# Cumulative gate sums as two 16-bit products on the gate's halves, and a weight split placed earlier in even steps

## The chip, the cores and the metric

The kernel runs on all 8 cores of one Trainium2 chip. Each core works on 4 of the 32 sequences (256 rows of 1024 features) and reads the same weights; nothing is exchanged between cores. The metric is the device time of the slowest core in microseconds (us).

## The reference, cut to what matters

The block makes h from a complex state-space kernel, adds an attention with two branches to it, and then a linear layer with low-rank experts. The change is in the linear branch of the attention. The gate g of a key head is the log-sigmoid of k over 16; the scan multiplies its state by exp(g) at every position:

```python
gs = jax.nn.log_sigmoid(g.astype(jnp.float32)) / GATE_NORM

def step(S, x):
    q_t, k_t, v_t, g_t = x
    S = S * jnp.exp(g_t)[..., None] + k_t[..., None] * v_t[..., None, :]
    return (S, jnp.einsum('bhk,bhkv->bhv', q_t, S))
...
o_ = 0.5 * y + 0.5 * o_lin
```

The kernel replaces the scan by products of 64 x 64 blocks, for which it needs the cumulative sums of the gate over the positions of a sequence. They come out of one product with a constant triangular matrix `cum`, whose entries are 0, 1/16 and -1/16. Their exponentials scale the queries (`eG`) and the keys (`eGn`).

## The kernel before

Five parts follow each other: the tokens' stage (to about 44 us), a layer norm (to 55), the attention (to about 267), the output projection with `Wo` (its first products lie between the last steps of the attention, the rest ends at about 305), and the last linear layer (to the end). Each engine has its instructions in an order written out by hand; engines wait for each other by semaphores, and within one engine a result that the next instruction reads is waited for as well.

**Steps and groups.** A group g (0 to 7) is one key head with its 4 query heads; its two tiles of 128 rows are the steps n = 2g and 2g + 1, so there are 16 steps. Work of different kinds runs with a lag: in step n, TensorE does the query projection of n, `transposes` and `scores` of n - 1, `p_transpose` of n - 2 and `values` of n - 3. `run` walks over the names in a list, one for even and one for odd steps; after each name it calls `beside`, in which weight work is put at a place (step, name).

**TensorE, even step:** `kvB` (second half of the key and value projection), `v` (`values`, L792), `qa` (first half of the query projection), `t` (`transposes`, from L728), `q5`, `pt`, `q6`, `qc`, `s` (`scores`, L765 to L775), `G` (`cumulate`, L758). Odd step: `v`, `qa`, `q5`, `q6`, `qc`, `t`, `pt`, `kvA`, `s`. Projections are three 16-bit products per 128 features (L695 to L697): weights and inputs are each split into a high and a low half. `transposes` of tile n waits, besides its inputs (`q_roped`, `q_decayed`, `k_roped`, `k_decayed`), for `o_copied` at n + 1 - `V_LAG` with `V_LAG` = 2, since one of the outputs of `values` shares bank 4 with its own output; that copy is the `o_copy` issued in the same step.

**ScalarE, even step:** `q_exp` (L810), `s_exp` (L825), `q_share` (L818, needs `qrs_ready` of VectorE's `q_recip`), `kv_copy` (L834), `gates` (L839 to L843, the log-sigmoid's parts), `o_copy` (L874), `t_copy` (L855 to L859), `k_exp` (L849), `decays` (L865, L866, which wait for the product `G_done`).

**VectorE, even step:** `q_max` (L893), `s_soft` (L922, and the score maximum L924), `q_recip` (L910), `q_rope` (L900 to L904), `q_decay` (L917, which needs `q_share`), `s_prob` (L928, L931), `k_rope` (L939 to L949; L949 makes `gate` and signals `gate_ready`), `k_tlow` (L953), `q_tlow` (L957), `pt_add` (L974). The odd step has `k_decay` (L963, L967) in place of `k_rope`.

**Weight halves.** `halves` looks at fp32 words in place as two 16-bit parts: the upper 16 bits as bf16, and the lower 16 bits as f16, into which the difference of the word and its high part is written (L550, 128 x 1536 elements for a quarter of a group's weights). The four quarters of group g are split in the steps n = 2(g - 1) and n + 1, at the places `(n, "sp")`, `(n, "pta")`, `(n + 1, "ss")` and `(n + 1, "sp")`, that is behind `s_prob`, `pt_add`, `s_soft` and `s_prob`. GpSimd does the same for the first seven `Wo` pieces (L610), two parts of 512 per step for the first 16 parts, each pair released by `kt_copied` (L953). At the start it casts the mask to bf16 (`constants_low`, L686).

Of the kernel before, what the change touches and what calls it, by code (L numbers as in the profile page):

```python
# [8 lines left out]
BF16 = mybir.dt.bfloat16  # L9
U16 = mybir.dt.uint16  # L10
ALU = mybir.AluOpType
# [5 lines left out]
P = 128  # L17
# [115 lines left out]
def positive(eng, sem, value):  # L133

    if value > 0:
        eng.wait_ge(sem, value)
# [355 lines left out]
def halves(words):  # L492

    high = words.bitcast(BF16).rearrange("p (n two) -> p two n", two=2)[:, 1, :]
    low = words.bitcast(F16).rearrange("p (n two) -> p two n", two=2)[:, 0, :]
    return high, low
# [129 lines left out]
def attention_stage(nc, io, m):  # L626
    sem, bank = m.sem, m.bank
    ident, rope, masks, cum, xh, xl = m.ident, m.rope, m.masks, m.cum, m.xh, m.xl
# [3 lines left out]
    kx, gate, Ek, eGn = (W.take(TILES, DH) for _ in range(4))  # L632
# [14 lines left out]
    G, KRP, KDP = KG[:, 0:TILES, :], KG[:, TILES, :], KG[:, TILES + 1, :]  # L647
    SC, PTP = bank[6][:, 0:4 * POS].rearrange("p (j t) -> p j t", j=4), bank[6][:, 0:H2 * P]
    LT = bank[6][:, 4 * POS:].rearrange("p (h t) -> p h t", h=GRP)
    OP = [bank[i][:, 0:GRP * POS].rearrange("p (h t) -> p h t", h=GRP) for i in (7, 4)]  # L650
    own = lambda b: slice(b * POS, (b + 1) * POS)

    kv_done, kv_copied, q_done = sem("kv_done"), sem("kv_copied"), sem("q_done")
    qmax_ready, q_read, qexp_done, q_roped, qrs_ready, q_decayed = (sem(n) for n in
# [3 lines left out]
    kabs_done, knegexp_done, kln_done, gate_ready, G_done, eG_done = (sem(n) for n in  # L658
        ("kabs_done", "knegexp_done", "kln_done", "gate_ready", "G_done", "eG_done"))
# [2 lines left out]
    sc_done, smax_ready, sexp_done, srs_ready, p_ready = (sem(n) for n in  # L662
        ("sc_done", "smax_ready", "sexp_done", "srs_ready", "p_ready"))
    pt_done, pt_copied, o_done, o_copied = (sem(n) for n in ("pt_done", "pt_copied", "o_done", "o_copied"))
    mask_ready, q_shared = sem("mask_ready"), sem("q_shared")

    m.kv_copied, m.q_done, m.o_copied, m.q_read, m.qexp_done, m.qt_copied, m.qt_low = (
        kv_copied, q_done, o_copied, q_read, qexp_done, qt_copied, qt_low)
# [14 lines left out]
    def constants_low(pool):  # L683

        pool.wait_ge(m.consts_in, 48)
        nc.gpsimd.tensor_copy(m.maskb[:], masks[:, 0, :]).then_inc(mask_ready, 1)  # L686

    def tensor(pe, beside):
        mm = nc.tensor.matmul
# [63 lines left out]

        def cumulate(g):
            pe.wait_ge(gate_ready, g + 1)
            positive(pe, eG_done, g)
            positive(pe, kt_copied, TILES * g)
            mm(G.rearrange("p t d -> p (t d)"), cum[:], gate[:].rearrange("p t d -> p (t d)"), start=True, stop=True,  # L758
               skip_group_check=True).then_inc(G_done, 1)

        def scores(n, p):
            if n == 0:
# [23 lines left out]
        def values(n, p):  # L786
# [4 lines left out]
            for b in range(2):  # L791
# [5 lines left out]
        run([("kvB", None), ("v", 3), ("qa", 0), ("t", 1), ("q5", 0), ("pt", 2), ("q6", 0), ("qc", 0), ("s", 1), ("G", None)],  # L797
            [("v", 3), ("qa", 0), ("q5", 0), ("q6", 0), ("qc", 0), ("t", 1), ("pt", 2), ("kvA", None), ("s", 1)],
            {"kvA": kv_first, "kvB": kv_second, "qa": q_first, "G": cumulate, "q5": q_fifth, "q6": q_sixth, "qc": q_last, "t": transposes,
             "s": scores, "pt": p_transpose, "v": values}, beside)  # L800

# [79 lines left out]
    def vector(dve, beside):  # L881
        v = nc.vector

        def rope_tab(table, dims):
            for _ in range(len(dims) - len(table.shape)):
                table = table.unsqueeze(1)
            return table.broadcast_to(dims)
# [45 lines left out]
        def k_rope(g):  # L933
            Kg = K[:, g % 2]
            k4 = Kg.rearrange("p t (x d) -> p t x d", x=2)
            dims = [P, TILES, 2, DH // 2]
            dve.wait_ge(kv_copied, g + 1)
            positive(dve, kexp_done, g)
            v.tensor_reduce(knb, Kg, X, ALU.max, negate=True).then_inc(kmax_ready, 1)  # L939
            positive(dve, k_roped, g)  # L940
            v.tensor_tensor(kt1[:], k4, rope_tab(cos, dims), ALU.mult)
            v.tensor_tensor(kt2[:, :, ::-1, :], k4, rope_tab(sines, dims), ALU.mult).then_inc(k_terms, 1)
            dve.wait_ge(k_terms, g + 1)
            positive(dve, t_done, TILES * (g - 1))
            v.tensor_tensor(KR[:, g % 2].rearrange("p t d -> p (t d)"), kt1[:].rearrange("p t x d -> p (t x d)"),
                            kt2[:].rearrange("p t x d -> p (t x d)"), ALU.add).then_inc(k_roped, 1)
            dve.wait_ge(kln_done, g + 1)
            positive(dve, G_done, g)
            v.scalar_tensor_tensor(gate, Kg, 0.0, kx, ALU.min, ALU.subtract).then_inc(gate_ready, 1)  # L949

        def k_tlow(n, p):
            dve.wait_ge(kt_high, n + 1)
# [17 lines left out]
        def pt_add(n, p):  # L970
# [6 lines left out]
        run([("qm", 1), ("ss", 2), ("qi", 1), ("qr", 1), ("qd", 1), ("sp", 2), ("kr", None), ("ktl", 1), ("qtl", 1), ("pta", 2)],  # L977
            [("qm", 1), ("ss", 2), ("qi", 1), ("qr", 1), ("kd", None), ("qd", 1), ("sp", 2), ("ktl", 1), ("qtl", 1), ("pta", 2)],
            {"kr": k_rope, "kd": k_decay, "qm": q_max, "qr": q_rope, "qd": q_decay, "qi": q_recip, "ktl": k_tlow, "qtl": q_tlow, "ss": s_soft,
             "sp": s_prob, "pta": pt_add}, beside)  # L980

    return dict(tensor=tensor, scalar=scalar, vector=vector, constants_low=constants_low)


# [213 lines left out]
def build(nc, io):  # L1198
    with ExitStack() as ctx:
        m = Names()  # L1200
# [14 lines left out]
        m.LB = halves(m.LB_words[:])  # L1215
        m.ident, m.rope, m.masks = m.sb("ident", [P, P]), m.sb("rope", [P, 3, DH // 2]), m.sb("masks", [P, 2, POS])
        m.identb, m.maskb = m.sb("ident_bf16", [P, P], BF16), m.sb("mask_bf16", [P, POS], BF16)
        m.cum, m.before, m.bias = m.sb("cum", [P, P]), m.sb("before", [P, NE, NE]), m.sb("bias", [P, HID])
        m.eps, m.halfpi = m.sb("eps", [P, 1]), m.sb("halfpi", [P, 1])
        m.bank = [ctx.enter_context(nc.psum_tensor(f"bank{i}", [P, HALF], F32)) for i in range(8)]  # L1220
# [5 lines left out]
        m.wo_used = m.sem("wo_used")  # L1226
        wts = weights_stage(nc, io, m)
        att = attention_stage(nc, io, m)
        wo = wo_weights_stage(nc, io, m)
        out = output_stage(nc, io, m, wo)  # L1230
# [2 lines left out]
        lows = {}  # L1233
        for g in range(1, KVH):
            n = (g - 1) * TILES
            for i, (step, name) in enumerate(((n, "sp"), (n, "pta"), (n + 1, "ss"), (n + 1, "sp"))):
                lows[step, name] = (g, i)
        wo_lows = {(STEPS, "pta"): [WO_POOL], (STEPS + 1, "pta"): [WO_POOL + 1]}

# [193 lines left out]
```

## Time and profile before

| What | us |
|---|---|
| Median of 3 runs | 339.49 (339.37 to 340.12) |
| The profiled execution as a whole | 341.34 |
| Its slowest core, first to last instruction (core 0) | 339.8 |
| The other cores | 336.7 to 338.0 |
| TensorE busy in core 0 | 296.1 (87%) |
| VectorE busy | 260.6 (77%) |
| ScalarE busy | 155.7 (46%) |
| GpSimd busy | 67.8 (20%) |

The profile is one execution on the slowest core. PE is TensorE's matmuls, PEld its weight loads (they run beside the matmuls), DVE VectorE, ACT ScalarE, POOL GpSimd. A line of a timeline has the start, the duration, the engine, the line of the kernel, the operation, the tiles with their shapes, the count, and in brackets the idle time ahead of it with what ended it by the profile ("issue": nothing that it shows). An fp32 matmul shows as two records, since it takes two passes, each with its own weight load. Durations of neighbours overlap: what an instruction takes of its engine is the distance to the next one's start.

The chain of work that ended last lies on TensorE for 77% of the span and on VectorE for 13%.

### The profile page before, as it was taken

How to read it: one execution, taken by the hardware profiler on the slowest of the kernel's cores; microseconds unless marked ns; L12 is line 12 of the kernel's file. 1: busy time of each engine (PE TensorE's matmuls, PEld its weight loads, DVE VectorE, ACT ScalarE, POOL GpSimd, SP SyncE). 2: the span in 40 equal slices, each digit the busy share in tenths (PEclk: the TensorE clock that was granted, in tenths of full speed). 3: DMA queues.
4: the chain of work that ended last, by engine and by line, in shares of the span. 5: the costliest groups of instructions: out<-in, count | busy, mean ns of one | idle time of the engine just before them, and what ended most of it. 6: DMA issues, size and time to landing. Idle time of an engine off the chain costs nothing.

```text
span 339.8 us, 5728 instructions; the slowest of 8 cores (336.7 to 339.8 us)
## 1 busy us (share of the span) xinstructions
PE 296.1 (87%) x2016; PEld 170.9 (50%) x2041; DVE 260.6 (77%) x456; ACT 155.7 (46%) x556; POOL 67.8 (20%) x59
## 2 busy tenths in 40 slices
PE   1406548999999999999999999999899999999995
PEld 0106536657555566475575565654444444444542
DVE  3899976587997989989979979875735899748241
ACT  2836235347557657656665775576632200003100
POOL 0167990000031420422220000213321000000220
PEclk9999855999999999999999999999999999999999
DMA  6999910009999037055083090280455992000003
GB/s 147 309 261 308 329 74 0 2 0 255 311 355 308 13 88 285 0 152 223 0 249 125 13 343 17 85 288 1 142 231 163 315 280 110 0 1 2 0 2 123
DMA packets 10620, 50.19 MB, mean 148 GB/s; under 512 B 1696, under 2 KB 2432, under 8 KB 8544
## 3 DMA queue, kind: packets, MB, share of 16 engines
q1 hardware_dynamic: 10336, 49.42, 45.0%
q10 hardware_dynamic: 256, 0.40, 0.7%
q8 instruction: 17, 0.28, 0.3%
q14 instruction: 11, 0.09, 0.1%
HBM read 48.77 MB, written 1.05 MB: 147 GB/s over the span
## 4 chain that ended last, share of the span: by engine, by line
PE 77%; DVE 13%; issue 4%; ACT 3%; DMA 2%; SPq 0%; DVEq 0%
PE bank L1031 16%; PE bank L696 12%; PE bank L697 12%; PE bank L695 11%; PE bank L792 3%; PE bank L775 3%; DVE group L550 3%; PE bank L1066 2%; PE bank L1067 2%; PE bank L1068 2%; PE bank L733 2%; PE bank L731 2%; DMA ident_bf<-in_ident_bf 2%; PE bank L773 2%; DVE base_parts L325 1%
## 5 line engine op out<-in xcount | busy, mean ns | idle before, releaser
L696 PE MATMUL bank<-group,x_high 128*128 128x256 f16 (+1 forms) x256 | 85.8, 335 | 2.3 <-issue 2.2
L697 PE MATMUL bank<-group,x_low 128*128 128x256 bf16 (+1 forms) x256 | 85.6, 334 | 0.0
L695 PE MATMUL bank<-group,x_high 128*128 128x256 bf16 (+1 forms) x241 | 80.0, 332 | 0.7 <-DVE x_low L482 0.7
L550 DVE TENSOR_TENSOR group<-group 128x1536 f16<-128x1536 f32 (+1 forms) x38 | 72.8, 1938 | 0.0
L610 POOL TENSOR_TENSOR base_parts<-base_parts 128x512 f16<-128x512 f32 x16 | 21.5, 1368 | 101.2 <-DVE work L953 57.6
L695 PEld LDWEIGHTS bank<-group,x_high 128*128 128x128 f16 x256 | 24.9, 97 | 23.4 <-issue 8.1
L697 PEld LDWEIGHTS bank<-group,x_low 128*128 128x128 f16 x256 | 24.8, 97 | 19.3
L1031 PE MATMUL bank<-group,oT 128*128 128x512 f16 (+1 forms) x141 | 33.0, 387 | 0.2
L696 PEld LDWEIGHTS bank<-group,x_high 128*128 128x128 f16 x256 | 24.9, 97 | 15.4
L810 ACT ACTIVATE work<-bank,work 128x128 f32<-128x128 f32 x64 | 22.7, 374 | 11.6 <-issue 10.6
L245 PE MATMUL bank<-base_parts,work 64*64 64x64 f32 x256 | 10.4, 250 | 19.4 <-DVE base_parts L325 19.4
L1031 PE MATMUL bank<-base_parts,oT 128*128 128x512 f16 (+1 forms) x108 | 26.0, 387 | 0.5 <-issue 0.3
L610 POOL TENSOR_TENSOR group<-group 128x512 f16<-128x512 f32 x12 | 12.2, 1043 | 70.6 <-DVE work L953 70.6
L825 ACT ACTIVATE work<-bank,work 128x64 f32<-128x64 f32 x64 | 19.4, 330 | 9.9 <-DVE work L924 9.9
L1031 PEld LDWEIGHTS bank<-group,oT 128*128 128x128 bf16 x144 | 13.7, 96 | 18.3 <-issue 0.3
L818 ACT ACTIVATE work<-work 128x128 f32<-128x128 f32 x64 | 20.7, 422 | 0.2 <-DVE work L910 0.2
L859 ACT ACTIVATE work<-bank 128x512 f16<-128x512 f32 (+1 forms) x32 | 17.4, 595 | 6.8 <-PE bank L733 6.8
L245 PEld LDWEIGHTS bank<-base_parts,work 64*64 64x64 f32 x256 | 9.9, 163 | 20.6 <-issue 20.6
L1126 POOL TENSOR_TENSOR h_rows<-h_rows,bias 128x1024 f32<-128x1024 f32 x2 | 4.8, 2394 | 67.3 <-DVE work L1167 67.3
L1031 PEld LDWEIGHTS bank<-base_parts,oT 128*128 128x128 bf16 x112 | 10.4, 96 | 14.5 <-issue 1.4
L1084 ACT ACTIVATE work<-work,eps 128x1 f32<-128x1 f32 x2 | 0.6, 294 | 37.0 <-DVE work L1113 37.0
L610 DVE TENSOR_TENSOR group<-group 128x2048 f16<-128x2048 f32 x6 | 15.7, 2702 | 0.0
(187 smaller groups left out, 543.3 us busy)
## 6 DMA issues: line engine op xcount, KB each, us to landing
group<-in_wqkv SPq DMA_DIRECT2D x32, 768.0 KB, 11.7
group<-in_wo SPq DMA_DIRECT2D x9, 1024.0 KB, 10.3
base_parts<-in_wo SPq DMA_DIRECT2D x7, 1024.0 KB, 16.4
group<-in_base SPq DMA_DIRECT2D x8, 512.0 KB, 5.4
out_rows<-h_rows SPq DMA_DIRECT2D x4, 256.0 KB, 2.1
ag<-in_ag SPq DMA_DIRECT2D x1, 544.0 KB, 24.2
bias<-in_base_b SPq DMA_DIRECT2D x1, 512.0 KB, 15.6
lb<-in_lb SPq DMA_DIRECT2D x1, 512.0 KB, 24.4
```

The source lines that it names most:

```text
L245: last = nc.tensor.matmul(pH[hh][q][:, jj].rearrange("p c a -> p (c a)"), e[own(hh), j, :], w[own(hh), j].rearrange("p c a -> p (c a)"), s ...
L550: last = engine.tensor_tensor(rest, part, high, ALU.subtract)
L610: last = engine.tensor_tensor(rest, part, high, ALU.subtract)
L695: mm(out, xh[:, c, tok], wv[0], start=(c == 0), stop=False, skip_group_check=True)
L696: mm(out, xh[:, c, tok], wv[1], start=False, stop=False, skip_group_check=True)
L697: last = mm(out, xl[:, c, tok], wv[0], start=False, stop=(c == KC - 1), skip_group_check=True)
L775: last = mm(LT[own(b)].rearrange("p h t -> p (h t)"), KDT[:, own(b)], ET[:, b].rearrange("p h t -> p (h t)"), start=True, stop=True, skip_ ...
L810: last = a(E[:, p, h, :], QP[p][:, h * DH:(h + 1) * DH], ACT.Exp, bias=qnb[:, p, h:h + 1], accum_out=qsum[:, p, h:h + 1])
L818: last = a(E[:, p, h, :], E[:, p, h, :], ACT.Copy, scale=qrs[:, p, h:h + 1])
L825: last = a(Es[:, p, j, :], SC[:, j, :], ACT.Exp, bias=snb[:, p, j:j + 1], accum_out=ssum[:, p, j:j + 1])
L859: a(dst.rearrange("p b h t -> p h b t"), src[:].rearrange("p h (b t) -> p h b t", b=2), ACT.Copy).then_inc(qt_copied, 1)
L1031: last = nc.tensor.matmul(Y[t][y][:], m.oT[:, t, head, :], w, start=(head == 0 and part == 0), stop=(head == HEADS - 1 and part == 1))
```

## The change

The gate gets the same in-place halves as the weights: after L949 VectorE waits for its own result (`gate_made`) and writes the low half into the lower 16 bits of the same words; `gate_ready` is signalled after that. `cumulate` makes two products, with the high half as bf16 and the low half as f16, against a bf16 copy of `cum`, added up in the same bank. GpSimd makes this copy once, ahead of the mask's cast, and the product waits for the signal of that cast. Of the four splits of a group's weights, the first goes from the place `(n, "sp")` to `(n, "ss")`, that is from behind `s_prob` to behind `s_soft`, whose last instruction is the score maximum.

```diff
--- before.py
+++ after.py
@@ -649,6 +649,7 @@
     LT = bank[6][:, 4 * POS:].rearrange("p (h t) -> p h t", h=GRP)
     OP = [bank[i][:, 0:GRP * POS].rearrange("p (h t) -> p h t", h=GRP) for i in (7, 4)]
     own = lambda b: slice(b * POS, (b + 1) * POS)
+    gate_high, gate_low = halves(gate.rearrange("p t d -> p (t d)"))
 
     kv_done, kv_copied, q_done = sem("kv_done"), sem("kv_copied"), sem("q_done")
     qmax_ready, q_read, qexp_done, q_roped, qrs_ready, q_decayed = (sem(n) for n in
@@ -662,7 +663,7 @@
     sc_done, smax_ready, sexp_done, srs_ready, p_ready = (sem(n) for n in
         ("sc_done", "smax_ready", "sexp_done", "srs_ready", "p_ready"))
     pt_done, pt_copied, o_done, o_copied = (sem(n) for n in ("pt_done", "pt_copied", "o_done", "o_copied"))
-    mask_ready, q_shared = sem("mask_ready"), sem("q_shared")
+    mask_ready, q_shared, gate_made = sem("mask_ready"), sem("q_shared"), sem("gate_made")
 
     m.kv_copied, m.q_done, m.o_copied, m.q_read, m.qexp_done, m.qt_copied, m.qt_low = (
         kv_copied, q_done, o_copied, q_read, qexp_done, qt_copied, qt_low)
@@ -683,6 +684,7 @@
     def constants_low(pool):
 
         pool.wait_ge(m.consts_in, 48)
+        nc.gpsimd.tensor_copy(m.cumb[:], cum[:])
         nc.gpsimd.tensor_copy(m.maskb[:], masks[:, 0, :]).then_inc(mask_ready, 1)
 
     def tensor(pe, beside):
@@ -753,10 +755,11 @@
 
         def cumulate(g):
             pe.wait_ge(gate_ready, g + 1)
+            pe.wait_ge(mask_ready, 1)
             positive(pe, eG_done, g)
             positive(pe, kt_copied, TILES * g)
-            mm(G.rearrange("p t d -> p (t d)"), cum[:], gate[:].rearrange("p t d -> p (t d)"), start=True, stop=True,
-               skip_group_check=True).then_inc(G_done, 1)
+            mm(G.rearrange("p t d -> p (t d)"), m.cumb[:], gate_high, start=True, stop=False, skip_group_check=True)
+            mm(G.rearrange("p t d -> p (t d)"), m.cumb[:], gate_low, start=False, stop=True, skip_group_check=True).then_inc(G_done, 1)
 
         def scores(n, p):
             if n == 0:
@@ -946,7 +949,9 @@
                             kt2[:].rearrange("p t x d -> p (t x d)"), ALU.add).then_inc(k_roped, 1)
             dve.wait_ge(kln_done, g + 1)
             positive(dve, G_done, g)
-            v.scalar_tensor_tensor(gate, Kg, 0.0, kx, ALU.min, ALU.subtract).then_inc(gate_ready, 1)
+            v.scalar_tensor_tensor(gate, Kg, 0.0, kx, ALU.min, ALU.subtract).then_inc(gate_made, 1)
+            dve.wait_ge(gate_made, g + 1)
+            v.tensor_tensor(gate_low, gate.rearrange("p t d -> p (t d)"), gate_high, ALU.subtract).then_inc(gate_ready, 1)
 
         def k_tlow(n, p):
             dve.wait_ge(kt_high, n + 1)
@@ -1215,6 +1220,7 @@
         m.LB = halves(m.LB_words[:])
         m.ident, m.rope, m.masks = m.sb("ident", [P, P]), m.sb("rope", [P, 3, DH // 2]), m.sb("masks", [P, 2, POS])
         m.identb, m.maskb = m.sb("ident_bf16", [P, P], BF16), m.sb("mask_bf16", [P, POS], BF16)
+        m.cumb = m.sb("cum_bf16", [P, P], BF16)
         m.cum, m.before, m.bias = m.sb("cum", [P, P]), m.sb("before", [P, NE, NE]), m.sb("bias", [P, HID])
         m.eps, m.halfpi = m.sb("eps", [P, 1]), m.sb("halfpi", [P, 1])
         m.bank = [ctx.enter_context(nc.psum_tensor(f"bank{i}", [P, HALF], F32)) for i in range(8)]
@@ -1233,7 +1239,7 @@
         lows = {}
         for g in range(1, KVH):
             n = (g - 1) * TILES
-            for i, (step, name) in enumerate(((n, "sp"), (n, "pta"), (n + 1, "ss"), (n + 1, "sp"))):
+            for i, (step, name) in enumerate(((n, "ss"), (n, "pta"), (n + 1, "ss"), (n + 1, "sp"))):
                 lows[step, name] = (g, i)
         wo_lows = {(STEPS, "pta"): [WO_POOL], (STEPS + 1, "pta"): [WO_POOL + 1]}
```

## Rows read from the trace of the kernel before

**Rows 1.** busy time, one group: PE, PEld, DVE, ACT, POOL, clock, DMA, GB/s.

```profile
138.86:162.41 23.55, 23.05 (x163) 14.04 (x165) 21.28 (x39) 15.10 (x62) 5.82 (x5) 1.00 0.41 135
```

**Rows 2.** timeline, ScalarE, step 4: start, duration, engine, line, operation, tiles, count.

```profile
105.62 1.28 ACT L818 ACTIVATE work<-work 128x128 f32<-128x128 f32 x4
107.20 0.60 ACT L834 ACTIVATE work<-bank 128x512 f32<-128x512 f32 x1 [0.30 <-PE bank L792]
109.05 0.64 ACT L874 ACTIVATE oT<-bank 128x256 bf16<-128x256 f32 x2
```

**Rows 3.** timeline: `transposes` in steps 4, 2, 5; L874 in 5; step 13.

```profile
110.02 0.14 PEld L728 LDWEIGHTS bank<-ident,work 128*128 128x128 f32 x1 [0.65 <-issue]
85.20 0.14 PEld L728 LDWEIGHTS bank<-ident,work 128*128 128x128 f32 x1
121.71 0.14 PEld L728 LDWEIGHTS bank<-ident,work 128*128 128x128 f32 x1
121.93 0.27 PE L728 MATMUL bank<-ident,work 128*128 128x128 f32 x1
120.20 0.70 ACT L874 ACTIVATE oT<-bank 128x256 bf16<-128x256 f32 x2
216.12 0.14 PEld L728 LDWEIGHTS bank<-ident,work 128*128 128x128 f32 x1 [0.32 <-issue]
```

**Rows 4.** timeline, VectorE: L917 of steps 5 and 13, and L904 of step 3.

```profile
120.86 0.69 DVE L917 TENSOR_TENSOR work<-work 128x512 f32<-128x512 f32 x1
215.36 0.69 DVE L917 TENSOR_TENSOR work<-work 128x512 f32<-128x512 f32 x1
95.77 1.15 DVE L904 TENSOR_TENSOR work<-work 128x512 f32<-128x512 f32 x1
```

**Rows 5.** timeline, TensorE, end of step 4: the product and `values` behind it.

```profile
115.24 0.70 PE L758 MATMUL bank<-work,cum 128*128 128x256 f32 x2
115.86 0.70 PE L792 MATMUL bank<-work 64*128 64x256 f32 x4
```

**Rows 6.** timeline, TensorE, step 4: 16-bit products and the fp32 load behind.

```profile
106.05 0.27 PE L696 MATMUL bank<-group,x_high 128*128 128x256 f16 x1
106.17 0.27 PE L697 MATMUL bank<-group,x_low 128*128 128x256 bf16 x1
106.37 0.30 PEld L792 LDWEIGHTS bank<-work 64*128 64x128 f32 x4 [0.22 <-issue]
```

**Rows 7.** timeline, VectorE, step 4 and the start of step 5.

```profile
104.34 0.17 DVE L910 RECIPROCAL work<-work 128x4 f32<-128x4 f32 x1
106.99 0.69 DVE L917 TENSOR_TENSOR work<-work 128x512 f32<-128x512 f32 x1 [0.58 <-ACT work L818]
108.15 1.99 DVE L550 TENSOR_TENSOR group<-group 128x1536 f16<-128x1536 f32 x1
110.68 0.42 DVE L942 TENSOR_TENSOR work<-work,rope 128x256 f32<-128x256 f32 x1
111.13 0.42 DVE L945 TENSOR_TENSOR work<-work 128x256 f32<-128x256 f32 x1
111.81 0.28 DVE L953 TENSOR_TENSOR work<-bank,work 128x128 f16<-128x128 f32 x1
112.01 0.68 DVE L957 TENSOR_TENSOR work<-bank,work 128x512 f16<-128x512 f32 x1
112.94 2.20 DVE L550 TENSOR_TENSOR group<-group 128x1536 f16<-128x1536 f32 x1
115.03 0.67 DVE L893 TENSOR_REDUCE work<-bank 128x4 f32<-128x512 f32 x1
```

**Rows 8.** timeline, GpSimd: the two of step 4 singly, those of step 8 together.

```profile
112.24 1.04 POOL L610 TENSOR_TENSOR base_parts<-base_parts 128x512 f16<-128x512 f32 x1 [9.23 <-DVE work L953]
113.24 2.77 POOL L610 TENSOR_TENSOR base_parts<-base_parts 128x512 f16<-128x512 f32 x1
159.35 3.76 POOL L610 TENSOR_TENSOR base_parts<-base_parts 128x512 f16<-128x512 f32 x2 [9.47 <-DVE work L953]
```

## Prediction

> **What bounds the kernel now.** I read the summary of engines and the chain that ended last first, then the busy time by stretch, then the timeline of single steps. From 98 us on the chain is TensorE almost without a break, and one group of the attention (two steps, 23.55 us) has TensorE busy for 23.05 at a granted clock of 1.00, VectorE for 21.28 [rows 1]. So a saving on TensorE counts, but VectorE has only some 2 us per group to spare, and where its order is changed one has to look who is released late. Two places in the timeline matter. In an even step the weight load of `transposes` (L728) starts at 110.02 after 0.65 us of idle, 0.33 after the end of the second `o_copy` (L874, 109.05 + 0.64) [rows 2, 3]. `transposes` waits for `o_copied`, and the `o_copy` in question is issued in this very step. In step 2, where no `o_copy` exists yet, and in odd steps, where L874 ends 0.8 us earlier (120.90 before 121.71), the same load shows no idle [rows 3]. I read this as: in even steps from 4 on, ScalarE's `o_copy` releases TensorE, on every one of the six. In an odd step VectorE is nearly as late: L917 (`q_decay`) ends at 121.55 and the load follows at 121.71 [rows 3, 4].
>
> **The product itself.** The fp32 product (L758, two passes) starts at 115.24 and `values` behind it at 115.86: 0.62 us [rows 5]. A 16-bit product with 256 columns takes 0.11 to 0.12 from start to start, and the fp32 weight load behind the last one comes 0.20 after its start [rows 6]. Two products cost 0.11 + 0.20 = 0.31, so 0.31 less; I count 0.30. Bounds: 0.40 if the fp32 load adds nothing (0.62 - 0.22), 0 if both weight loads and the extra wait stood bare. The projections read the same kind of halves in place at the 0.11 above, which is why I take the upper part. It happens eight times. For groups 0 and 1 VectorE's chain decides what follows, so it is worth nothing there. Groups 2 to 7 remain.
>
> **The cast of `cum` and the new waits.** The cast is one small GpSimd instruction ahead of the mask's, tens of us before group 0 needs it: nothing. The wait for `mask_ready` is met long before. The wait for `gate_made` holds VectorE for its own result; behind it in the queue stand L953, L957 and L974, for which TensorE's `scores` waits.
>
> **The gate's low half on VectorE.** A result waited for on the same engine costs 0.45 from start to start (L942 to L945, also 256 elements) [rows 7]. Low half and wait add 0.45 in each group; bounds 0.42 (by the element rate of L550) and 0.57 (its whole duration of 0.42 and 0.15 of waiting).
>
> **The moved low half (L550) in even steps.** It is 1.99 long, and an instruction starts some 0.1 before its predecessor's end (L957 after L953), so it shifts what follows by 1.88 [rows 7]. Today it stands behind `s_prob`, and VectorE idles 0.58 (0.67 from start to start, with that overlap) ahead of L917, waiting for ScalarE's `q_share` (L818). Moved, it stands between `s_soft` and `q_recip` (L910). Three effects, with step 4 as the example:
> (a) L917 comes at 108.19 and no longer waits; `k_rope` starts 0.67 earlier, the gate's low half gives 0.45 of it back, so L953 starts at 111.81 - 0.22 = 111.59.
> (b) L910 goes from 104.34 to 106.22. L818 needs its result and goes from 105.62 to 106.42 (0.17 of L910 and some 0.03 of signal). L834 follows L818 at 107.60, where it stands at 107.20 today after a wait for `values` [rows 2]. ScalarE has no idle from L834 to L874, so `o_copied` comes 0.39 late, and with it `transposes`: 110.41 for 110.02. That is more than the product gives.
> (c) L957 waits for ScalarE's copy of what `transposes` wrote, stands 1.99 behind its load and goes with it, to 112.40; the second low half (L550 in place `pta`) is due 0.93 later, at 113.33. GpSimd's two output-weight instructions are released by L953 and start 0.43 after it: 112.24 and 113.24 today, 112.02 and 113.02 then [rows 7, 8]. Now L550 is due at 112.94, while the first one runs; it lasts 2.20 instead of 1.99, and L893 follows 1.75 after that one's end of 113.28, while GpSimd's second one stretches from 1.04 to 2.77. Whoever comes second waits for the whole instruction of the other; L904 did so at 95.77 (1.15 for its usual 0.69) [rows 4]. Changed, L550 comes due 0.3 after GpSimd's second instruction has started and waits for its end at 114.06. L893 then starts at 115.81 instead of 115.03, 0.78 later.
>
> The rule of the Trainium skill, "SBUF — State Buffer", section "Who interferes with whom", speaks against the change here: a VectorE instruction with two SBUF inputs and a GpSimd instruction that reads SBUF block each other for a whole instruction, and the order of issue decides who waits. The trace agrees (L550 2.20 for 1.99, GpSimd's second 2.77 for 1.04). By this rule the sum below is +1.45; if nobody blocked anybody, it would be the +0.3 of the rival "port kept".
>
> **What the odd step makes of it.** From L893 to L917 VectorE shows no idle in step 5, so L917 ends at 121.55 + 0.78 = 122.33. The load follows at least 0.07 behind L917 (215.36 + 0.69, then 216.12) and its matmul at once: 122.43, where it stands at 121.93 now [rows 3, 4]. TensorE alone would be ready at 121.93 + 0.39 - 0.30 = 122.02. So a group of the kind of steps 4-5 costs +0.49. After that the next even step's VectorE work waits for `scores` again, and nothing is carried over but this shift.
>
> **The sum.** GpSimd works in the even steps 4, 6 and 8 (three such pairs, the last at 159.35 [rows 8]) but not in 10 and 12: 3 x 0.49 = +1.47. Steps 10-11: 0.39 - 0.30 = +0.09. Steps 12-13: in step 13 the load already waits for L917 (0.32 idle, 216.12) [rows 3], so up to 0.30 more is lost: +0.09 to +0.39, taken +0.24. Steps 14-15: no low half is moved (there is no further group) and VectorE idles behind `k_rope`, so only the product counts: -0.30. Steps 2-3: VectorE decides, the 0.67 less 0.45 would bring -0.22, but L904 at 95.77 waits for a GpSimd instruction that a DMA released, and ends when it ends: -0.05, bounds -0.25 and 0. Sum: 1.47 + 0.09 + 0.24 - 0.30 - 0.05 = **+1.45 us**. From about 245 us on TensorE runs through the output projection and passes the shift on. The profiled execution has a span of 339.8 (341.3 as its whole time), so 341.2 is its new span; against the median of 339.49 the same difference gives **340.9 us**.
>
> **Rivals.** (1) *TensorE isn't released by `o_copy`*, or ScalarE catches up: the six products count in full and the start keeps its -0.22: -2.0, 337.5 us. Against it: the idle appears in exactly the steps where L874 ends 0.33 ahead. For it: 0.33 is long for a signal, if L917's 0.07 is the measure. Chance 0.15. (2) *Port kept*: L550 doesn't wait for GpSimd's second instruction, or it comes at another time; then steps 4 to 9 cost 0.09 to 0.12 each: 0.33 + 0.09 + 0.24 - 0.30 - 0.05 = +0.3, 339.8 us, no difference. It needs L953 to start 0.3 later than I have it, that is a low half of the gate twice as dear. Chance 0.25. (3) *The products save nothing*, since loads and waits stand bare: steps 4 to 9 remain as VectorE has them (+1.47), steps 10 to 13 cost 0.39 each, steps 14-15 nothing: +2.2, 341.7 us. Chance 0.10. It decides where each 16-bit product takes over 0.3. (4) *Nothing of the move matters and the products are exposed only in part* (between 1 and 2, about 338.7): 0.05.
>
> **Chances.** The forecast has 0.45, and 0.03 of it may come out within 0.2% (0.7 us, about what a measurement can tell from no change), where rival 2 lies. Slower are the rest of it and rival 3, faster are rivals 1 and 4: faster 0.20, same 0.28, slower 0.52. The range from 339.0 to 341.9 holds the forecast with its bounds and rivals 2 and 3, and leaves out rivals 1 and 4, 0.20.
>
> **What would show it.** Right: L818 of even steps 0.8 later against L924, L728's load 0.33 behind L874 and 0.39 later in the step, L550 behind L974 in steps 4, 6 and 8 lasting about 2.7 and GpSimd's second instruction back at 1.04, L917 ending 0.07 ahead of the load in steps 5, 7 and 9, a group of 24.0 us there and 23.6 in steps 10-11, and 0.31 from the first cumulative product to `values`. Wrong: groups of 23.25 us (rival 1), or L550 still at 2.2 (rival 2).

## The result, and the profile after

The median is 341.21 us (340.62 to 341.49), beside 339.55 us for the kernel before: a ratio of 1.0035 with a 95% interval of 1.0018 to 1.0052. The change makes the kernel slower by 0.35%. On another chip the same pair gave 1.0036 (1.0023 to 1.0049).

The profiled execution took 341.27 us, its slowest core (core 5) has a span of 339.6. That is not longer than the 339.8 of the kernel before, so the loss can't be read from these two spans: the slowest core of the kernel before reaches step 1 late, at 74.97 us (its other cores between 71.60 and 73.17), core 5 here at 73.50. From step 15 to the end both take 100.3 us. What the change did has to be read between step 1 and step 15. The busy time of the engines and, below it, the chain that ended last, from the page of the changed kernel:

```profile
PE 294.6 (87%) x2041; PEld 167.5 (49%) x2041; DVE 264.9 (78%) x464; ACT 156.2 (46%) x556; POOL 63.8 (19%) x60
...
PE 58%; DVE 24%; issue 9%; ACT 7%; DMA 2%; DVEq 0%; SPq 0%; ACTq 0%
```

TensorE is busy for less than before (294.6 for 296.1) and is no longer alone on the chain: its share fell from 77% to 58%, VectorE's rose from 13% to 24%. Work was taken off TensorE, and yet it waits longer than it saves.

Where it went is seen best from one `transposes` of an even step to the next, as its first matmul starts. The next table sets the slowest cores beside each other, core 0 before and core 5 after (before: starts at 75.00, 98.35, 110.05, 133.60, 157.16, 180.72, 204.27, 227.85 and 239.73; after: 73.53, 96.68, 108.77, 132.90, 156.94, 181.06, 204.69, 227.96 and 239.54):

| From step to step | before | after | difference | by the prediction |
|---|---|---|---|---|
| 1 to 3 | 23.35 | 23.15 | -0.20 | -0.05 |
| 3 to 4 | 11.70 | 12.09 | +0.39 | +0.39 |
| 4 to 6 | 23.55 | 24.13 | +0.58 | +0.49 |
| 6 to 8 | 23.56 | 24.04 | +0.48 | +0.49 |
| 8 to 10 | 23.56 | 24.12 | +0.56 | +0.49 |
| 10 to 12 | 23.55 | 23.63 | +0.08 | +0.09 |
| 12 to 14 | 23.58 | 23.27 | -0.31 | -0.15 |
| 14 to 15 | 11.88 | 11.58 | -0.30 | -0.30 |
| together | | | +1.28 | +1.45 |

(The prediction's group of steps 12-13 holds the 0.39 of step 12's `transposes`, which stands in the row "10 to 12" here: 0.24 - 0.39 = -0.15.)

The other cores say the same. From the weight load of `transposes` in step 1 to that in step 15 the eight cores take 164.5 to 164.8 us before and 165.7 to 166.0 after, 1.18 us more on average, which is the 0.35% of the ratio.

The same groups in the busy time by stretch of the changed kernel, columns as in [rows 1]:

```profile
108.77:132.90 24.13, 23.29 (x165) 13.78 (x165) 22.11 (x39) 15.13 (x62) 4.08 (x4) 1.00 0.45 134
132.90:156.94 24.04, 23.28 (x164) 13.78 (x165) 22.04 (x39) 15.14 (x62) 4.08 (x4) 1.00 0.44 128
156.94:181.06 24.12, 23.29 (x164) 13.79 (x165) 22.13 (x40) 15.14 (x62) 4.08 (x4) 1.00 0.46 136
181.06:204.69 23.63, 23.09 (x164) 13.86 (x165) 21.45 (x40) 15.13 (x62) 0.00 (x0) 1.00 0.44 133
204.69:227.96 23.27, 23.10 (x165) 13.87 (x165) 20.48 (x41) 15.13 (x62) 3.04 (x3) 1.00 0.41 127
```

The last of the busy times, ahead of the clock, is GpSimd's: 4.08 us in the first three groups, nothing in the fourth. These first three are the ones that grew by half a microsecond; the fourth grew by 0.08, and the fifth, which ends in a step without a moved split, shrank by 0.31. The clock is granted in full (1.00) throughout.

Step 4 in the changed kernel, ScalarE's timeline (L821 is `q_share`, L837 `kv_copy`, L877 `o_copy`; it answers to [rows 2]):

```profile
104.76 1.28 ACT L821 ACTIVATE work<-work 128x128 f32<-128x128 f32 x4 [0.68 <-DVE work L913]
105.94 0.57 ACT L837 ACTIVATE work<-bank 128x512 f32<-128x512 f32 x1
107.77 0.64 ACT L877 ACTIVATE oT<-bank 128x256 bf16<-128x256 f32 x2
```

The idle of 0.68 us ahead of L821 wasn't there before. It waits for VectorE's reciprocal, and it ends 0.23 after L913 started. Then `kv_copy` follows without the old wait, and `o_copy` ends at 108.41. TensorE's weight loads of `transposes` in steps 4 and 5, as [rows 3]:

```profile
108.74 0.14 PEld L730 LDWEIGHTS bank<-ident,work 128*128 128x128 f32 x1 [1.03 <-issue]
...
120.77 0.14 PEld L730 LDWEIGHTS bank<-ident,work 128*128 128x128 f32 x1 [0.77 <-issue]
```

The load of step 4 stands 0.33 behind the end of `o_copy`, as before, with 1.03 us of idle for 0.65. The load of step 5 had no idle and now has 0.77.

VectorE, steps 4 and 5, as [rows 4, 7] (L913 is the reciprocal, L952 makes the gate, L954 its low half, L958 `k_tlow`, L962 `q_tlow`, L550 the split, L896 `q_max`, L920 `q_decay`):

```profile
102.67 2.00 DVE L550 TENSOR_TENSOR group<-group 128x1536 f16<-128x1536 f32 x1
104.53 0.19 DVE L913 RECIPROCAL work<-work 128x4 f32<-128x4 f32 x1
...
109.15 0.42 DVE L952 SCALAR_TENSOR_TENSOR work<-work 128x256 f32<-128x256 f32 x1
109.60 0.45 DVE L954 TENSOR_TENSOR work<-work 128x256 f16<-128x256 f32 x1
109.94 0.28 DVE L958 TENSOR_TENSOR work<-bank,work 128x128 f16<-128x128 f32 x1
110.72 0.69 DVE L962 TENSOR_TENSOR work<-bank,work 128x512 f16<-128x512 f32 x1 [0.49 <-ACT work L862]
...
111.66 2.61 DVE L550 TENSOR_TENSOR group<-group 128x1536 f16<-128x1536 f32 x1
114.17 0.67 DVE L896 TENSOR_REDUCE work<-bank 128x4 f32<-128x512 f32 x1
...
120.02 0.69 DVE L920 TENSOR_TENSOR work<-work 128x512 f32<-128x512 f32 x1
```

and GpSimd beside it, as [rows 8]:

```profile
110.37 2.04 POOL L610 TENSOR_TENSOR base_parts<-base_parts 128x512 f16<-128x512 f32 x2 [9.04 <-DVE work L958]
```

The moved split pushes L913 by 1.86 us. The low half with its wait costs 0.45 from L952 to L954 and 0.34 from L954 to L958. L962 waits 0.49 us for ScalarE's copy. GpSimd's pair starts 0.43 behind L958, so its second instruction runs from about 111.4 to 112.41. The split behind `pt_add` is due at 111.66, lasts 2.61 us, and L896 follows 1.76 behind GpSimd's end. In return the pair lasts 2.04 where it took 3.76. L920 of step 5 ends at 120.71, and the load above follows at 120.77, 0.06 later.

The product, TensorE's timeline at the end of step 4 (L761 and L762 are the two products, L795 `values`), as [rows 5]:

```profile
113.96 0.29 PE L761 MATMUL bank<-work,cum_bf 128*128 128x256 bf16 x1
114.09 0.27 PE L762 MATMUL bank<-work,cum_bf 128*128 128x256 f16 x1
114.29 0.70 PE L795 MATMUL bank<-work 64*128 64x256 f32 x4
```

It takes 0.33 us from L761 to L795, where the fp32 product took 0.62. So the saving is there, 0.29 to 0.30 us in each group from the second on. It is spent on waiting.

### The profile page after: what moved, and what is told of

Same layout as the page of the kernel before. It is cut to its first block, busy times and chain, and to the rows that moved or that the text cites. A ratio compares the mean times of both kernels' runs of the same rounds, so it can differ in the third digit from the quotient of the medians.

```text
span 339.6 us, 5770 instructions; the slowest of 8 cores (337.8 to 339.6 us)
## 1 busy us (share of the span) xinstructions
PE 294.6 (87%) x2041; PEld 167.5 (49%) x2041; DVE 264.9 (78%) x464; ACT 156.2 (46%) x556; POOL 63.8 (19%) x60
## 4 chain that ended last, share of the span: by engine, by line
PE 58%; DVE 24%; issue 9%; ACT 7%; DMA 2%; DVEq 0%; SPq 0%; ACTq 0%
PE bank L1036 17%; DVE group L550 8%; PE bank L697 6%; PE bank L698 6%; PE bank L699 6%; PE bank L1072 2%; PE bank L1073 2%; PE bank L1071 2%; PE bank L778 2%; PE bank L735 2%; PE bank L733 2%; DMA ident_bf<-in_ident_bf 2%; DVE base_parts L325 1%; PE bank L795 1%; PE bank L776 1%
## 5 line engine op out<-in xcount | busy, mean ns | idle before, releaser
L697 PE MATMUL bank<-group,x_high 128*128 128x256 bf16 (+1 forms) x256 | 84.9, 332 | 1.3 <-issue 0.8
L698 PE MATMUL bank<-group,x_high 128*128 128x256 f16 (+1 forms) x256 | 84.7, 331 | 0.0
L699 PE MATMUL bank<-group,x_low 128*128 128x256 bf16 (+1 forms) x256 | 84.6, 330 | 0.0
L550 DVE TENSOR_TENSOR group<-group 128x1536 f16<-128x1536 f32 (+1 forms) x38 | 74.0, 1970 | 0.0
L610 POOL TENSOR_TENSOR base_parts<-base_parts 128x512 f16<-128x512 f32 x16 | 17.4, 1112 | 105.1 <-DVE work L958 64.6
L697 PEld LDWEIGHTS bank<-group,x_high 128*128 128x128 f16 x256 | 24.5, 96 | 23.7 <-issue 8.8
L1036 PE MATMUL bank<-group,oT 128*128 128x512 bf16 (+1 forms) x144 | 33.2, 387 | 0.0
L698 PEld LDWEIGHTS bank<-group,x_high 128*128 128x128 f16 x256 | 24.6, 96 | 15.0
L1036 PE MATMUL bank<-base_parts,oT 128*128 128x512 bf16 x112 | 26.6, 387 | 0.0
L821 ACT ACTIVATE work<-work 128x128 f32<-128x128 f32 x64 | 20.7, 411 | 4.4 <-DVE work L913 4.4
```

The source lines that it names most:

```text
L550: last = engine.tensor_tensor(rest, part, high, ALU.subtract)
L610: last = engine.tensor_tensor(rest, part, high, ALU.subtract)
L697: mm(out, xh[:, c, tok], wv[0], start=(c == 0), stop=False, skip_group_check=True)
L698: mm(out, xh[:, c, tok], wv[1], start=False, stop=False, skip_group_check=True)
L699: last = mm(out, xl[:, c, tok], wv[0], start=False, stop=(c == KC - 1), skip_group_check=True)
L821: last = a(E[:, p, h, :], E[:, p, h, :], ACT.Copy, scale=qrs[:, p, h:h + 1])
```

## The experiments

Theory A is the prediction's: the moved split delays `q_share`, and through it `o_copy` and `transposes` of even steps; and it brings the other split beside GpSimd's second instruction, which makes VectorE late in odd steps. Rival B: the low half of the gate on VectorE makes the loss, and the move only hides some of it. Rival C: VectorE is late in odd steps for another reason than GpSimd. All runs were timed in five rounds against the kernel before. The three batches, each on a chip of its own, differ a little (the kernel before had medians of 340.10, 340.84 and 339.73 us), so ratios are compared, and the length of a group in the profile, which from core to core mostly differs by 0.1 us or less. The groups shown run from `transposes` of step 4 to that of step 6, and from step 10 to 12.

**The products alone.**

```diff
-            for i, (step, name) in enumerate(((n, "ss"), (n, "pta"), (n + 1, "ss"), (n + 1, "sp"))):
+            for i, (step, name) in enumerate(((n, "sp"), (n, "pta"), (n + 1, "ss"), (n + 1, "sp"))):
```

> The change without its second part: the weight split stays behind s_prob. Theory A (the loss is made by the moved split, which holds q_share and so o_copy, plus the port wait): even steps keep transposes at 0.33 us behind o_copy with no shift, L818 where it was; VectorE's 0.45 us for the gate's low half is now bare, so in odd steps 5, 7 and 9 q_decay ends 0.45 late against 0.28 of slack, +0.17 each; steps 10 to 13 +0.09 per pair, steps 14-15 -0.30, start up to +0.35: in all about +0.7 us, 340.2. The groups then take 23.7 us, not 24.1. Rival B (the low half of the gate on VectorE makes the whole loss, the move only hides a part of it): 341.7 or more.

Ratio 1.0002 (0.9989 to 1.0014). Busy time by stretch, and VectorE in steps 4 and 5:

```profile
108.47:132.25 23.78, 23.28 (x165) 13.79 (x165) 21.69 (x41) 15.12 (x62) 5.80 (x4) 1.00 0.41 127
179.79:203.37 23.58, 23.29 (x165) 13.78 (x165) 21.51 (x41) 15.10 (x62) 0.00 (x0) 1.00 0.41 142
```

```profile
110.34 0.45 DVE L954 TENSOR_TENSOR work<-work 128x256 f16<-128x256 f32 x1
...
111.81 2.19 DVE L550 TENSOR_TENSOR group<-group 128x1536 f16<-128x1536 f32 x1
...
119.73 0.69 DVE L920 TENSOR_TENSOR work<-work 128x512 f32<-128x512 f32 x1
```

The groups are 23.78 and 23.58 long, as theory A has them. L920 ends at 120.42, and the load of `transposes` of step 5 follows at 120.49: VectorE has 0.45 us more to do here, and TensorE can't use its product in odd steps. So the low half does cost something by itself, 0.23 per group, but not the 0.55 of the change. In time the products alone are no gain and no measurable loss; the 0.7 us that I expected lie outside the interval, whose upper end is 0.5 us. The profile has them, though: from step 1 to step 15 the eight cores take 165.3 to 165.7 us, 0.8 more than the kernel before on average, and 0.5 of it lies between step 1 and step 3. Why the time doesn't show it stays open. What lies ahead of step 1 scatters more than that: in the profile of the kernel before, step 1 begins between 71.6 and 75.0 us on the eight cores. The even step's load stood where it did.

**The move alone** (the same line changed the other way in the kernel before).

> The kernel before with the split moved behind s_soft and nothing else. Theory A: L818 0.8 us later in even steps 4 to 12, o_copy and with it transposes 0.39 later, 5 x 0.39 = +1.95, less up to 0.3 at the start: +1.6 to +1.9 us, about 341.3, with no product in the account; groups of 23.94 us. Rival B: the move gives VectorE 0.67 us back per group, so it costs nothing: 339.5 or a little less.

Ratio 1.0033 (1.0013 to 1.0053).

```profile
108.01:131.94 23.93, 23.39 (x164) 14.05 (x165) 21.55 (x39) 15.13 (x62) 4.08 (x4) 1.00 0.43 129
179.80:203.74 23.94, 23.40 (x165) 14.05 (x165) 21.29 (x39) 15.13 (x62) 0.00 (x0) 1.00 0.43 137
```

ScalarE in step 4 (L818 `q_share`, L874 `o_copy`):

```profile
104.01 1.28 ACT L818 ACTIVATE work<-work 128x128 f32<-128x128 f32 x4 [0.66 <-DVE work L910]
...
107.02 0.64 ACT L874 ACTIVATE oT<-bank 128x256 bf16<-128x256 f32 x2
```

L818 waits 0.66 us for the reciprocal, `o_copy` ends at 107.66, and the groups are 0.38 longer than before, with and without GpSimd's work (23.93 and 23.94). The move alone makes the kernel slower by as much as the whole change, so rival B falls: a loss of this size needs no low half. The low half has its part in the odd steps all the same. The split behind `pt_add` waits for GpSimd here too:

```profile
110.90 2.37 DVE L550 TENSOR_TENSOR group<-group 128x1536 f16<-128x1536 f32 x1
```

It lasts 2.37 us (2.36 in steps 6 and 8), and the groups with GpSimd's work are still no longer than those without. So the wait alone doesn't make TensorE late in odd steps. In the change VectorE has 0.45 us more to do there, and TensorE arrives 0.30 earlier. The total is 1.1 us and not 1.6 to 1.9, since the start gained 0.7 us (from step 1 to step 3: 22.67 for 23.35).

**One place later.** The move is right in what it wants, to fill VectorE's idle time, but it stands in front of the instruction that ScalarE waits for.

```diff
-            for i, (step, name) in enumerate(((n, "ss"), (n, "pta"), (n + 1, "ss"), (n + 1, "sp"))):
+            for i, (step, name) in enumerate(((n, "qi"), (n, "pta"), (n + 1, "ss"), (n + 1, "sp"))):
```

> The change with the split one place later, behind q_recip instead of s_soft: ScalarE's q_share gets its input at once, VectorE's order is otherwise the same. Theory A: transposes of even steps back at its old place, the second split waits only 0.1 us for GpSimd, TensorE keeps all of the product: 6 x 0.30 and 0.2 at the start, -2.0 us, 337.5; groups of 23.25 us. Rival B: 341, as the change itself.

Ratio 0.9920 (0.9901 to 0.9940), 337.50 us.

```profile
108.13:131.42 23.29, 23.10 (x164) 13.86 (x165) 21.52 (x41) 15.10 (x62) 5.80 (x4) 1.00 0.41 128
177.94:201.20 23.26, 23.11 (x165) 13.87 (x165) 21.52 (x41) 15.10 (x62) 0.00 (x0) 1.00 0.43 136
```

23.29 and 23.26: the product's 0.3 us arrive in full, in both kinds of group. The two kernels differ in nothing but whether the reciprocal of 0.17 us stands ahead of the split or behind it, and this is worth 1% of the time (3.3 us from step 1 to step 15).

**GpSimd's work elsewhere, first try.** The first 16 parts of the output weights are released by the count of `kt_copied`; three at a time in every second step should keep them out of the even steps.

```diff
-                turn = 1 + part // POOL_PER_STEP if x < WO_EARLY else WO_SECOND + (part - WO_EARLY * WO_PARTS) // WO_RATE
+                turn = 3 + 2 * (part // 3) if x < WO_EARLY else WO_SECOND + (part - WO_EARLY * WO_PARTS) // WO_RATE
```

> The change, with GpSimd's first 16 parts of the output weights released in odd steps alone, three at a time, so that none runs beside VectorE's second split of an even step. Theory A: o_copy and transposes of even steps stay 0.39 late, but the second split lasts 2.0 instead of 2.6 and q_decay of steps 5, 7 and 9 is no longer behind: groups 4 to 9 cost 0.09 instead of 0.55, in all +0.1 us against the kernel before, 339.7. Rival C (no port wait; VectorE is simply 0.4 late in the odd step): 341, as the change itself.

Ratio 1.0025 (1.0012 to 1.0039), not the 1.000 expected. The edit was off by one: the code waits for `turn + 1`, so the parts fell into the even steps 4, 6, 8, 10 and 12, three in each. The busy time by stretch, VectorE's split behind `pt_add`, and GpSimd beside it (the three together, then the third by itself), on core 1:

```profile
107.68:131.79 24.11, 23.29 (x164) 13.78 (x165) 22.14 (x40) 15.13 (x62) 4.75 (x3) 1.00 0.45 136
179.80:203.80 24.00, 23.28 (x164) 13.79 (x165) 22.02 (x40) 15.13 (x62) 4.74 (x3) 1.00 0.46 148
```

```profile
110.57 2.62 DVE L550 TENSOR_TENSOR group<-group 128x1536 f16<-128x1536 f32 x1
```

```profile
109.30 4.75 POOL L610 TENSOR_TENSOR base_parts<-base_parts 128x512 f16<-128x512 f32 x3 [58.78 <-DVE work L958]
...
111.29 2.76 POOL L610 TENSOR_TENSOR base_parts<-base_parts 128x512 f16<-128x512 f32 x1
```

By accident this is the opposite test. In the change, GpSimd has nothing to do in steps 10 to 12 and the group there takes 23.63; here it has three instructions there, and the group takes 24.00. That is 0.37 more, and the split behind `pt_add` of step 10 lasts 2.52 us where it lasted 1.97. Where GpSimd goes, most of the half microsecond goes. The rows also show how the two alternate: the split is due at 110.57, while GpSimd's second instruction runs (110.30 to 111.34), and ends at 113.19; the third waits for it and lasts 2.76 us instead of 1.04.

**GpSimd's work elsewhere, put right.**

```diff
-                turn = 1 + part // POOL_PER_STEP if x < WO_EARLY else WO_SECOND + (part - WO_EARLY * WO_PARTS) // WO_RATE
+                turn = 2 + 2 * (part // 3) if x < WO_EARLY else WO_SECOND + (part - WO_EARLY * WO_PARTS) // WO_RATE
```

> The change, with GpSimd's first 16 parts released in the odd steps 3, 5, 7 and so on, three at a time (the run before with this aim had the count one too high, so that they fell into the even steps). Theory A: no second split of an even step meets a GpSimd instruction, all of them last 2.0 us, TensorE's transposes of odd steps come 0.09 late per group and not 0.55; transposes of even steps stay 0.39 late. All five groups 23.64 us, 1.3 to 1.5 us less than the change, about 339.5, the ratio to the kernel before 0.999 to 1.001. Rival C (VectorE late in odd steps for another reason): groups 4 to 9 stay at 24.1 us.

Ratio 0.9950 (0.9932 to 0.9968).

```profile
108.12:131.76 23.64, 22.76 (x163) 13.87 (x165) 21.51 (x40) 15.13 (x62) 3.04 (x3) 1.00 0.44 141
179.02:202.66 23.64, 22.76 (x163) 13.87 (x165) 21.50 (x40) 15.12 (x62) 3.04 (x3) 1.00 0.41 142
```

```profile
111.01 2.01 DVE L550 TENSOR_TENSOR group<-group 128x1536 f16<-128x1536 f32 x1
```

The split behind `pt_add` lasts 2.01 us again, and both groups take 23.64: the 0.49 of steps 4 to 6 comes and goes with the wait for GpSimd, and rival C falls. `transposes` of even steps is still late, which is why it isn't 23.26. The ratio is lower than expected by 0.4 to 0.6%. Part of that is the start, which I hadn't counted (22.67 from step 1 to 3, for 23.15 in the change: no GpSimd instruction meets VectorE there either); the rest isn't explained by the profile. From step 1 to step 15 this kernel takes 163.9 to 164.1 us, 0.7 less than the kernel before, and that would be a ratio of 0.998. The other three ratios of this batch also came out 0.1 to 0.3% lower than the same count gives, while the kernel before was about 1 us slower than in the other batches. The lengths of the groups don't depend on that.

**`o_copy` first, in the kernel before.** This tests the link from `o_copy` to `transposes` without any part of the change.

```diff
-        run([("qe", 1), ("se", 2), ("qn", 1), ("kvc", None), ("kg", None), ("o", 3), ("tc", 1), ("ke", None), ("d", None)],
+        run([("qe", 1), ("se", 2), ("qn", 1), ("o", 3), ("kvc", None), ("kg", None), ("tc", 1), ("ke", None), ("d", None)],
```

> The kernel before with o_copy of even steps put ahead of kv_copy and gates in ScalarE's order, nothing else. Theory A (transposes of even steps are released by o_copy): the idle of 0.65 us ahead of its weight load in the even steps goes, TensorE gains 0.32 us there; in odd steps VectorE allows 0.28. Groups of 23.25 us, in all -1.6 to -1.8 us, ratio 0.995. Rival 1 (another cause of that idle): it stays, no difference.

Ratio 0.9930 (0.9903 to 0.9956). ScalarE in step 4, the load of `transposes`, and the groups:

```profile
107.02 0.66 ACT L874 ACTIVATE oT<-bank 128x256 bf16<-128x256 f32 x2 [0.22 <-PE bank L792]
107.57 0.60 ACT L834 ACTIVATE work<-bank 128x512 f32<-128x512 f32 x1
```

```profile
109.40 0.14 PEld L728 LDWEIGHTS bank<-ident,work 128*128 128x128 f32 x1
```

```profile
109.63:132.95 23.32, 22.98 (x164) 14.05 (x165) 21.27 (x39) 15.13 (x62) 5.80 (x4) 1.00 0.43 139
179.56:202.77 23.21, 22.87 (x164) 14.13 (x165) 21.07 (x39) 15.13 (x62) 0.00 (x0) 1.00 0.42 144
```

`o_copy` now ends at 107.68, and the idle of 0.65 us ahead of the load has gone. That settles the link: in the kernel before, TensorE waited for `o_copy` in every even step from 4 on.

**`o_copy` first, in the changed kernel** (the same edit).

> The change with o_copy of even steps put ahead of kv_copy and gates. Theory A: the late q_share no longer reaches transposes, which come 0.7 us earlier in the step than in the change; the second split then meets only the first GpSimd instruction; groups of 23.05 us against 24.1, in all -3.2 us against the kernel before, ratio 0.990 to 0.991. Rival (transposes are held by q_decay or the split itself): 24.1 us stay.

Ratio 0.9867 (0.9841 to 0.9893).

```profile
107.86:130.98 23.12, 23.10 (x166) 13.86 (x165) 21.62 (x41) 15.19 (x63) 5.81 (x4) 1.00 0.44 128
177.14:200.05 22.91, 22.91 (x165) 13.88 (x164) 21.41 (x41) 15.19 (x63) 0.00 (x0) 1.00 0.48 146
```

23.12 and 22.91, for 24.13 and 23.63. The split still stands behind `s_soft` and `q_share` is still late; it simply no longer holds anybody. In the groups with GpSimd's work 0.21 us are left for VectorE.

**All three repairs.** The split behind `q_recip`, `o_copy` first, GpSimd's parts in odd steps.

> All three repairs on the change: the split behind q_recip, o_copy ahead of kv_copy, GpSimd's parts in odd steps alone. Theory A: per group 0.32 from o_copy and 0.30 from the product, 22.93 us, no wait on VectorE left: 6 x 0.62 and 0.3 at the start, -4.0 us, ratio 0.988. If VectorE's queue is the next bound in odd steps, groups of 23.05 us and 0.990, as with o_copy alone.

Ratio 0.9838 (0.9815 to 0.9860), 335.30 us, the fastest of all.

```profile
107.43:130.34 22.91, 22.91 (x165) 13.87 (x164) 21.41 (x41) 15.13 (x62) 3.04 (x3) 1.00 0.46 149
176.15:199.06 22.91, 22.91 (x165) 13.88 (x164) 21.40 (x41) 15.14 (x62) 3.04 (x3) 1.00 0.43 144
```

TensorE is busy for the whole 22.91 us of a group. It beats both kernels. The ratio is lower than the 0.988 expected, as with the others of this batch.

**The same without the products.** The kernel before with the three repairs, so that the product is priced where nothing else limits.

> The best version so far without the two 16-bit products: the kernel before with the split behind q_recip, o_copy ahead of kv_copy and GpSimd's parts in odd steps. It gives the product's price by itself: groups of 23.22 us, 0.31 above the 22.91 of the version with the products, and a start shorter by up to 0.7 us; ratio to the kernel before 0.992. If the products bring nothing of their own, the groups take 22.91 here too.

Ratio 0.9917 (0.9893 to 0.9942).

```profile
106.69:129.90 23.21, 22.87 (x164) 14.12 (x164) 21.18 (x40) 15.14 (x62) 3.04 (x3) 1.00 0.49 150
176.31:199.52 23.21, 22.87 (x164) 14.12 (x164) 21.21 (x40) 15.14 (x62) 3.04 (x3) 1.00 0.47 151
```

23.21 to 22.91: 0.30 us per group is what the products bring once TensorE alone sets the pace. From step 1 to step 15 they bring 1.4 us (161.4 to 160.0), since between step 1 and step 3 the kernel without them is 0.46 shorter (22.21 for 22.67), about the price of the low half. The two ratios, of different batches, lie further apart than that.

**The split behind `q_recip` in the kernel before.**

> The kernel before with the split behind q_recip and nothing else. Theory A: transposes of even steps are held by o_copy, which this place leaves alone, and odd steps are TensorE's; groups stay at 23.55 us, only the start gains 0.3 to 0.7 us: ratio 0.998 to 0.999. If VectorE's room in itself set the pace, groups would shorten by up to 0.67 us, ratio 0.99.

Ratio 1.0005 (0.9986 to 1.0023).

```profile
107.40:131.03 23.63, 23.47 (x164) 13.96 (x165) 21.60 (x40) 15.13 (x62) 4.08 (x4) 1.00 0.45 138
178.30:201.88 23.58, 23.39 (x164) 14.04 (x165) 21.23 (x40) 15.12 (x62) 0.00 (x0) 1.00 0.44 142
```

23.63 and 23.58: room on VectorE alone brings nothing in the steady part. It even costs 0.08 in the first: the earlier `k_tlow` starts GpSimd earlier (108.92), so that the split behind `pt_add` (110.29) comes second to its second instruction and lasts 2.52 us for 2.20. The start is shorter (22.67 from step 1 to 3), and from step 1 to step 15 that leaves 0.5 us, but the time doesn't show it.

**The change once more,** beside the last two.

> The change itself once more, on the chip of the two runs beside it, as their measure. Theory A: slower than the kernel before by 0.3 to 0.5% here too, groups of 24.1 us in steps 4 to 9 and 23.6 in 10-11.

Ratio 1.0036 (1.0023 to 1.0049), groups of 24.10 and 23.63 us.

## Why the prediction came out as it did

The measured +1.66 us of the medians (+1.19 by the ratio) lies beside the +1.45 forecast. The two delays that make the loss were foreseen with their causes; two smaller terms of the sum were wrong. Point by point:

- **The product saves 0.30.** Measured 0.29 in place (0.62 to 0.33) and 0.30 per group with everything else out of the way.
- **The low half costs VectorE 0.45.** Measured 0.45 + 0.34 between L952 and L958, where there were 0.34 before: 0.45.
- **(b) `o_copy` and `transposes` of even steps come 0.39 late.** Shown: +0.39 from step 3 to 4; the move alone makes a group 0.38 longer; with `o_copy` first the idle is gone.
- **(c) The second split waits for GpSimd's second instruction.** Shown by moving GpSimd both ways. L550 lasted 2.61, 2.7 was foretold. That the wait reaches TensorE takes the low half as well: with the move alone it is 0.38 long and costs nothing.
- **The odd step.** The three groups with GpSimd's work cost 0.54 on average and not 0.49. The way is the one foretold (L920 ends 0.06 ahead of the load), the size is a little off: from L962 to the end of L920 VectorE took 9.99 us where it took 9.54, 0.45 more, and I had 0.39.
- **Steps 12-13, "up to 0.30 more is lost", taken +0.24: wrong.** Nothing was lost: the +0.09 of the pair before would have been right. In step 13 the kernel before has a pause on VectorE, 0.43 us from the reciprocal to the next instruction where other steps have 0.08 to 0.10, for which the profile shows no cause:

```profile
212.70 0.69 DVE L900 TENSOR_TENSOR work<-bank,rope 128x512 f32<-128x512 f32 x1 [0.25 <-issue]
```

  It makes L917 late (load at 216.12 after 0.32 idle). It is no chance of one execution: all eight cores have it, and so have all cores of the kernels with the move alone, with the split behind `q_recip` and with the three repairs but no products; with `o_copy` first alone it is smaller (0.16 to 0.19). None of the kernels with the products has it, and 12 to 14 took 23.27 in the change, -0.31. I took it for a trait of the step that the change would keep. What makes it, and why it goes with the changed program, stays open.
- **The start, taken -0.05: too little.** It brought -0.20 on the slowest cores and -0.26 on average of the eight (23.34 to 23.59 before, 23.11 to 23.27 after), and that is about the full -0.22 which I had set aside. I had pinned the end of `L904` to a DMA, through the GpSimd instruction that it waits for. On four of the eight cores of the kernel before it doesn't wait at all (0.69 us). On the slowest core of the changed kernel it does wait (1.14), but GpSimd's pair is itself held by VectorE's split (its first instruction lasts 2.15 us instead of 1.08), and ends 21.21 us after the load of step 1, for 21.40 before.
- These misses go both ways: +0.15 for the three groups, -0.16 and -0.15 for the other two, -0.17 together with the rest. So the total is closer than its terms.
- Two slips in the working: 122.43 less 121.93 is 0.50 and not 0.49, and rival 2's 0.3 us would have asked for a low half of 0.75 us, which is less than twice as dear.
- The doubt that I gave rival 1, that 0.33 us is long for a signal, has an answer in the trace. It also holds the instructions that only wait, which the views leave out. In step 4 of the kernel before, `o_copied` is raised at 109.70, and three of them, each for two semaphores, stand at 109.73, 109.84 and 109.94 on TensorE ahead of the load at 110.02, which waits for a seventh. `o_copied` is in the first; the ones behind it are worked off, 0.11 us apiece, only when it has come. `q_decay`'s semaphore is in the last, and there the load follows 0.06 to 0.07 behind. That reordering them would gain something wasn't tried.

## What to carry to other kernels

Before moving work into an engine's idle time, look which small result that engine owes to another one just there: 1.9 us of splitting ahead of a reciprocal of 0.17 us cost more than the optimisation gained; behind the reciprocal the gain arrived in full. If an engine that seems to bound the kernel shows regular idle in front of one instruction, look for the copy that releases its output bank; putting that copy first brought 0.7% by itself, where the products brought nothing by themselves. And when VectorE's work shifts by a few tenths of a microsecond, check on which side of GpSimd's next instruction it now falls.

## What the runs showed of the hardware that I had not expected

VectorE and GpSimd pay very unequally by who comes first: 2.61 us for VectorE's split and 2.04 for GpSimd's pair when VectorE comes second to the second instruction, 2.20 and 3.76 when it comes during the first. The sum of both is smaller in the first case, and yet it is the slower kernel. Of the Trainium skill's page "SBUF — State Buffer", section "Who interferes with whom", the rule that the port pair which the two share is an exclusive lock, and that the order of issue decides who blocks, fits every one of these rows. With three GpSimd instructions in a row (4.75 us, for 3.04 where nothing meets them) VectorE's split got in behind the second of them: it lasted 2.62 us, and the third GpSimd instruction 2.76 for its 1.04. So a train of GpSimd instructions isn't one block; VectorE waits for the one that runs, and the next one waits for VectorE.
